# Attention and mixture of experts on one core: h's upper part computed and multiplied first, and a program end without GpSimd's drain

### What does this kernel compute?

```python
x = x + xattn(ctx, ctx, layernorm(x))     # x: 4 x 512 x 256, ctx: 4 x 64 x 256, 16 heads
xf = layernorm(x).reshape(2048, 256)
sh = gelu(einsum('nd,sdh->snh', xf, sw1) + sb1[:, None, :])          # 2 shared experts, h = 512
shared_out = (einsum('snh,shd->nd', sh, sw2) + sb2.sum(0)) / 2
topv, topi = top_k(xf @ router_w + router_b, 2)                       # 2 of 8 routed experts
h = gelu(einsum('nd,edh->enh', xf, w1) + b1[:, None, :])
y = einsum('enh,ehd->end', h, w2) + b2[:, None, :]
x = x + shared_out + sum over the token's two experts of softmax(topv) * y
```

### What was edited?

ScalarE writes `h_hi` before `g`, in the chunks and in the tiles. TensorE waits for `h_hi`, runs the products of `h_hi` with the weights' lower and upper parts (8 matmuls), then waits for `h_lo` and runs its products with the weights' upper part (4 matmuls). The waits that released the source after the second gelu now name `g`'s semaphore. The block of engine programs is opened with `no_gpsimd_drain=True`.

```diff
-        block = es.enter_context(nc.Block())
+        block = es.enter_context(nc.Block(no_gpsimd_drain=True))
...
-                    A.activation(g[:, n % 2], h_bank[n % 2], ACT.Gelu, bias=bias).then_inc(g_done, 1)
                     if n >= 2:
                         act.wait_ge(y_psum, n - 1)
                     A.activation(h_hi[:, n % 2], h_bank[n % 2], ACT.Gelu, bias=bias).then_inc(hhi_done, 1)
+                    A.activation(g[:, n % 2], h_bank[n % 2], ACT.Gelu, bias=bias).then_inc(g_done, 1)
...
-                    A.activation(four(g[:, n % 2]), hb[:, n % 2], ACT.Gelu).then_inc(g3_done, 1)
...
                     A.activation(four(h_hi[:, n % 2]), hb[:, n % 2], ACT.Gelu).then_inc(h3hi_done, 1)
+                    A.activation(four(g[:, n % 2]), hb[:, n % 2], ACT.Gelu).then_inc(g3_done, 1)
...
-                        dve.wait_ge(h3hi_done, n - 1)
+                        dve.wait_ge(g3_done, n - 1)
...
-                pe.wait_ge(hlo_done, m + 1)
+                pe.wait_ge(hhi_done, m + 1)
...
-                    for i, (a, b) in enumerate(((h_hi, s_lo), (h_lo, s_hi), (h_hi, s_hi))):
-                        last = T.matmul(y_bank[u], a[:, m % 2, u * P:(u + 1) * P], b[:, e, wc],
-                                        start=(m % CPG == 0 and i == 0), stop=(m % CPG == CPG - 1 and i == 2))
+                    for i, b in enumerate((s_lo, s_hi)):
+                        T.matmul(y_bank[u], h_hi[:, m % 2, u * P:(u + 1) * P], b[:, e, wc], start=(m % CPG == 0 and i == 0), stop=False)
+                pe.wait_ge(hlo_done, m + 1)
+                for u in range(TPG):
+                    last = T.matmul(y_bank[u], h_lo[:, m % 2, u * P:(u + 1) * P], s_hi[:, e, wc], start=False, stop=(m % CPG == CPG - 1))
...
-                        pe.wait_ge(hhi_done, n - 1)
+                        pe.wait_ge(g_done, n - 1)
...
-                        pe.wait_ge(hhi_done, CHUNKS - 1 + t)
+                        pe.wait_ge(g_done, CHUNKS - 1 + t)
...
-                    pe.wait_ge(h3lo_done, n + 1)
+                    pe.wait_ge(h3hi_done, n + 1)
...
-                        for a, b in ((h_hi, w_lo), (h_lo, w_hi), (h_hi, w_hi)):
-                            last = T.matmul(res_bank[n % 2], a[:, n % 2, c * P:(c + 1) * P],
-                                            b[:, bass.ds(e, 1), C * HF + c * D:C * HF + (c + 1) * D].squeeze(1),
-                                            start=(k == 0), stop=(k == 3 * HC - 1))
-                            k += 1
+                        for b in (w_lo, w_hi):
+                            T.matmul(res_bank[n % 2], h_hi[:, n % 2, c * P:(c + 1) * P],
+                                     b[:, bass.ds(e, 1), C * HF + c * D:C * HF + (c + 1) * D].squeeze(1),
+                                     start=(c == 0 and b is w_lo), stop=False)
+                    pe.wait_ge(h3lo_done, n + 1)
+                    for c in range(HC):
+                        last = T.matmul(res_bank[n % 2], h_lo[:, n % 2, c * P:(c + 1) * P],
+                                        w_hi[:, bass.ds(e, 1), C * HF + c * D:C * HF + (c + 1) * D].squeeze(1),
+                                        start=False, stop=(c == HC - 1))
                     last.then_inc(res_psum, 1)
```

More of the change, by code:

```diff
@@ L1114, in _ @@
                         pe.wait_ge(acc_done, NT - 2 + n + 1)
-                    k = 0
                     for c in range(HC):
-                        for a, b in ((h_hi, w_lo), (h_lo, w_hi), (h_hi, w_hi)):
-                            last = T.matmul(res_bank[n % 2], a[:, n % 2, c * P:(c + 1) * P],
-                                            b[:, bass.ds(e, 1), C * HF + c * D:C * HF + (c + 1) * D].squeeze(1),
-                                            start=(k == 0), stop=(k == 3 * HC - 1))
-                            k += 1
+                        for b in (w_lo, w_hi):
[7 more added lines that the diff above has]
+                                        start=False, stop=(c == HC - 1))
                     last.then_inc(res_psum, 1)
```

### What did one profiled run look like?

One profiled execution on the slowest core, in us unless ns is written; L12 is line 12 of the kernel. 1 busy time (PEld: TensorE's weight loads), 2 busy tenths in 40 slices (PEclk: granted clock), 3 DMA queues, 4 the chain that ended last, 5 costly groups with the idle time before them and its releaser, 6 DMA issues.

```text
span 372.7 us, 8139 instructions
## 1 busy us (share of the span) xinstructions
PE 325.5 (87%) x2306; PEld 273.8 (73%) x2306; DVE 227.8 (61%) x484; ACT 222.4 (60%) x407; POOL 188.8 (51%) x249
## 2 busy tenths in 40 slices
PE   4979987897788998758998999999999999999940
PEld 3757755565557887647997987998998988889830
DVE  0589989779526466448666455665666666566530
ACT  1266677667576766343764647666667667676530
POOL 4329899999712587768100002454544454535550
PEclk9999999999899999899999999999999999999995
DMA  7960000061000923246851302445444444544231
GB/s 255 405 263 1 3 1 30 14 200 55 2 2 7 348 87 130 100 140 180 294 186 56 129 27 47 74 71 87 66 81 76 78 81 73 85 74 71 32 44 14
DMA packets 22778, 36.93 MB, mean 99 GB/s; under 512 B 3248, under 2 KB 16944, under 8 KB 22352
## 3 DMA queue, kind: packets, MB, share of 16 engines
q1 hardware_dynamic: 14848, 25.06, 20.4%
q0 software_dynamic: 7456, 10.04, 15.5%
q10 hardware_dynamic: 432, 1.31, 1.0%
HBM read 23.21 MB, written 13.19 MB: 98 GB/s over the span
## 4 chain that ended last, share of the span: by engine, by line
PE 70%; POOL 10%; ACT 6%; DVE 5%; issue 5%; DMA 1%; ACTq 0%; DVEq 0%; POOLq 0%
PE psS L1093 15%; PE psP L1118 14%; PE psS L1044 10%; PE psS L958 6%; PE psP L958 6%; PE psS L1105 4%; POOL Pr L423 4%; PE psD L893 2%; PE psP L1019 2%; PE psD L994 2%; POOL s_lo L381 2%; PE psS L909 2%; PE psA L1006 1%; ACT PT L555 1%; ACT Pr L549 1%
## 5 line engine op out<-in xcount | busy, mean ns | idle before, releaser
L470 POOL DMA_INDIRECT out<-xres,xg x39 | 61.3, 1571 | 58.0 <-DVE xres L860 41.8
L816 DVE TENSOR_TENSOR h_lo<-g,h_hi 128x512 fp32r<-128x512 f32 x32 | 22.6, 706 | 51.0 <-ACT h_hi L576 29.0
L1118 PE MATMUL psP<-w_lo,h_hi 128*128 x156 | 47.2, 303 | 3.3 <-DVE h_lo L868 3.3
L846 DVE TENSOR_TENSOR sraw<-psS,b1T 128x512 f32<-128x512 f32 x39 | 27.0, 692 | 31.9 <-PE psS L1105 27.8
L573 ACT ACTIVATE g<-psS,sb1T 128x512 f32<-128x512 f32 x32 | 22.0, 688 | 38.9 <-PE psS L1044 34.4
L1118 PE MATMUL psP<-w_hi,h_hi 128*128 x156 | 43.8, 281 | 0.0
L1118 PE MATMUL psP<-w_hi,h_lo 128*128 x156 | 43.7, 280 | 0.0
L611 ACT ACTIVATE g<-sraw 128x512 f32<-128x512 f32 x39 | 24.6, 632 | 26.3 <-DVE sraw L846 26.2
L423 POOL TENSOR_TENSOR Pr<-Pr,inv 128x1024 f32<-128x1024 f32 x16 | 31.3, 1955 | 14.3 <-DVE inv L805 14.2
L603 ACT ACTIVATE sraw<-psS 128x512 f32<-128x512 f32 x39 | 23.3, 597 | 18.9 <-PE psS L1093 13.4
L1093 PE MATMUL psS<-w_lo,xt_hi 128*128 x78 | 34.2, 439 | 0.4 <-issue 0.2
(11 more groups left out here) (196 smaller groups left out, 933.3 us busy)
## 6 DMA issues: line engine op xcount, KB each, us to landing
wraw<-in_w SPq DMA_DIRECT2D x16, 512.0 KB, 5.5
xg<-xg_d SPq DMA_DIRECT2D x39, 130.0 KB
sraw<-in_sw SPq DMA_DIRECT2D x2, 1024.0 KB, 11.3
out<-xres SPq DMA_DIRECT2D x4, 512.0 KB
xres<-in_x SPq DMA_DIRECT2D x3, 512.0 KB, 9.6
xTs<-in_xT SPq DMA_DIRECT2D x3, 512.0 KB, 10.2
xg_d<-filler SPq DMA_DIRECT2D x8, 130.0 KB
s_free<-in_b SPq DMA_DIRECT2D x1, 1024.0 KB, 4.8
```

The costliest lines, as they stand in the source:

```text
L470: pool.indirect_dma_start(out, bass.IndirectOffsetOnAxis(ap=xg[:, t % NXB, D:D + 1].bitcast(U32), axis=0), y[:, t % NYB], None, compute_op ...
L816: V.tensor_tensor(out=h_lo[:, n % 2], in0=g[:, n % 2], in1=h_hi[:, n % 2].bitcast(F32), op=ALU.subtract).then_inc(hlo_done, 1)
L846: V.tensor_tensor(out=hb[:, n % 2], in0=four(hT_bank[n % 2]), in1=b1T[:, bass.ds(e, 1), :].squeeze(1).unsqueeze(2).to_broadcast([P, HC, P] ...
L1118: last = T.matmul(res_bank[n % 2], a[:, n % 2, c * P:(c + 1) * P], b[:, bass.ds(e, 1), C * HF + c * D:C * HF + (c + 1) * D].squeeze(1), st ...
```

### What were the times without the change?

| what | before |
|---|---|
| time, median of 3 runs | 375.81 us |
| profiled execution, its own time | 374.38 us |
| span of the profile | 372.7 us |
| TensorE (PE) busy | 325.5 us, 87% of the span |
| VectorE (DVE) busy | 227.8 us, 61% |
| ScalarE (ACT) busy | 222.4 us, 60% |
| GpSimd (POOL) busy | 188.8 us, 51% |
| second products of the tiles, L1118, PE | 3 groups of x156, 280 to 303 ns each |
| `h_lo` of the chunks, L816, DVE | x32, 706 ns each |
| `h_lo` of the tiles, L868, DVE | x39, 692 ns each |
| idle before L958 | 9.4 us, of which DVE `h_lo` ended 6.7 us |
| idle before the first group of L1118 | 3.3 us, all ended by DVE `h_lo` |

### What was expected?

TensorE was taken to limit the routed tiles, with gains only where it idled for h_lo and at the end. From 375.8 us, less 2.5 (chunks), 0.9 (last tile) and 2.0 (drain): 370.4 us, range 367.0 to 373.8.

### What happened to the run time?

The edit saved 3.5% of the run time.

The kernel takes 362.82 us with the change, the median of 10 runs (361.07 to 365.09), against 376.25 us before, the median of 10 runs (374.10 to 379.31): a ratio of 0.9646, 95% interval [0.9598, 0.9693]. That is 13.4 us less, where 5.4 us were forecast. Executions that lie more than 1.5% above the fastest of their kernel are left out of all ratios, though not of the medians, and the trace of the experiment with the chunks put back, whose execution took 374.92 us, is left out of the comparisons of traces for the same reason.

A forecast was written before the change was run, and what follows sets the result against it.

The forecast's parts named there:

- the worst-sized term: At the program's end, after the last scatter: leaving out GpSimd's drain was estimated to save 2 us, between 0 and 4.
- There the new order finds nothing to win: Routed tiles: TensorE is the limit, busy 59.76 of 60 us between 240 and 300 us, so no gain there.
- the second mis-sized term: Last tile: TensorE's 1.28 us idle for h_lo is shortened by starting on h_hi, counted as 0.9 us.
- the 1.06 us of eight matmuls early: Each stall for h_lo: 8 of 12 matmuls can run early, giving at most 1.06 us per stall.
- three waits of TensorE for `h_lo` among the chunks: Shared chunks: stalls of 2.72, 1.23 and 2.79 us, together counted as 2.5 us gained instead of 3.2.
- VectorE's routing tables: Shared chunks: VectorE also works through these during the stalls, so part of the first gain waits; 2.5 instead of 3.2 us.
- The way to slower: Tiles and chunks: wait and new addresses mid-products open 0.15 us gaps, 10.7 us in all, giving 381 us; slower chance 0.04.

### Why was the prediction wrong in size?

The direction was right: faster was given 0.70. The time was not: 370.4 us with a range from 367.0 to 373.8, against 362.82 us measured.

**The main cause of the gain is the drain, and it was the worst-sized term.** The prediction put it at 2 us, between 0 and 4, as it could not divide the 9.3 us between the last scatter and the end of the span. Of these 9.3 us it is 6.45, and the trace of the kernel before had a row for it. The page and the timeline leave out what an engine's sequencer does, but the rows of the line on which GpSimd waits for its last scatters (473), and of the one that closes the block of engine programs (113), list it (duration in ns, then the start in us):

```profile
L473 POOLq EVENT_SEMAPHORE  x2: 17/30/42, 365.7 to 365.7; - x2
L113 POOLq DRAIN  x1: 6447/6447/6447, 366.0 to 366.0; - x1
```

So the 9.3 us divide into about 2.3 us from the last scatter's end at 363.40 us to its landing, 6.45 us of drain, and some 0.5 us for the rest. With the drain alone left out the kernel took 370.31 us instead of 376.69, and only 2.64 us followed the last scatter; with the whole new order and the drain put back, 9.16 us followed it. The prediction left most of the 9.3 us to the landing of the last scatter and the closing of the program, for which 2.7 us are enough. GpSimd's own program already waits for the landing of every scatter before the drain begins, so nothing covers the drain. What it takes grows with the DMAs that GpSimd has issued since the last drain: 3.40 us behind 39 landed DMAs, 0.17 us directly after that, and 3.25 us at the end when a drain in the middle had dealt with the first half.

**"There the new order finds nothing to win", of the tiles, was wrong at both ends.** It was read from a stretch in the middle where TensorE was busy 59.76 of 60 us, and that stays true there (59.20 after). Only the last tile was counted, with 0.9 us, and that made it the second mis-sized term. The stretch from the first tile to the last scatter shrank from 144.54 to 142.34 us in the profiled pair; three traces in the old order have 144.4 to 144.6 us and four in the new one 140.4 to 142.3, a mean gain of 3.0 us. The page of the kernel before had the hint: 3.3 us idle ahead of the tiles' second products, all ended by `h_lo`. The timeline has them as three waits, 0.92 us at the first tile, 1.12 at the last but one and 1.28 at the last, of which the prediction took the last. The first tile is the clearest. TensorE's timeline before, with the last but one tile below:

```profile
223.86 0.60 PE L1105 MATMUL psS<-ident,sraw 128*128 128x128 f32 x4
225.37 0.38 PE L1118 MATMUL psP<-w_lo,h_hi 128*128 x1 [0.92 <-DVE h_lo L868]
...
355.89 0.38 PE L1118 MATMUL psP<-w_lo,h_hi 128*128 x1 [1.12 <-DVE h_lo L868]
```

and after:

```profile
220.82 0.60 PE L1107 MATMUL psS<-ident,sraw 128*128 128x128 f32 x4
221.18 0.36 PE L1119 MATMUL psP<-w_lo,h_hi 128*128 x1
```

There the pipeline of tiles is not yet filled, so the second products of the first tile stood 1.51 us behind the start of the transposes ahead of them and stand 0.36 us behind it now: 1.15 us. At the other end, from the last transposes (354.17 us before, 350.29 after) to the last scatter, 7.67 us became 6.32: 1.35 us, near the 1.06 us of eight matmuls early. These two are 2.5 us. Between them TensorE's rhythm differs by less: most tiles start 3.46 to 3.48 us apart in the new order, where the old one had many of 3.5 to 3.6; in the profiled run part of that was given back in waits of 0.4 to 0.6 us ahead of three tiles' first products, which the profile gives to no engine. Why the old order was uneven is not shown.

**The chunks: the size came out near, and is the least certain part.** The prediction counted 2.5 us for three waits of TensorE for `h_lo` among the chunks, 2.72, 1.23 and 2.79 us long. In the profiled pair TensorE began the tiles 3.03 us earlier, and over the disturbed stretch the traces average 31.3 us in the old order and 27.9 in the new. Timing doesn't settle it: with the chunks alone put back to the old order the kernel took 366.97 us (ratio 0.9748 against 0.9646 of the whole change, so 3.8 us), and with the chunks alone in the new order and the drain out it took 365.30 against 372.64 us, 7.3 us less and hardly more than the drain's 6.5. The reason for the waits was also only half read, so that the size came near is in part luck. The prediction spoke of VectorE's routing tables; before each of the waits ScalarE had stood idle, as its timeline before shows, with one row of TensorE:

```profile
152.76 0.39 PE L1044 MATMUL psS<-xt_hi,s_hi 128*128 128x512 f32 x1
153.73 0.69 ACT L573 ACTIVATE g<-psS,sb1T 128x512 f32<-128x512 f32 x1 [3.50 <-PE psS L1044]
...
159.58 0.69 ACT L573 ACTIVATE g<-psS,sb1T 128x512 f32<-128x512 f32 x1 [3.55 <-remote]
...
165.45 0.69 ACT L573 ACTIVATE g<-psS,sb1T 128x512 f32<-128x512 f32 x1 [3.57 <-PE psS L1044]
```

Such idle times of ScalarE, 0.7 to 6.8 us, stand at about 150 to 178 us in the traces of both orders, in other places each time. They set when `h_hi` comes, and so when TensorE can go on; the order only shortens what follows. What ends them is open. By the rows it is not TensorE's work: the first products that the `g` at 159.58 us reads had ended by TensorE's row at 153.15 us, 6.4 us before it began, so the releaser named in these rows does not explain the wait. In every trace GpSimd issues its scatters through this stretch one behind another; whether they are the cause was not tested.

**The way to slower did not come.** The prediction feared a gap of 0.15 us in each tile and chunk, from the second wait in the middle of the products and the addresses worked out anew for the last four. There is none where `h_lo` is ready: in a tile in the middle the last product of `h_hi` starts at 239.79 us and the first of `h_lo` at 239.91, 0.12 us apart like their neighbours, and most tiles follow each other at 3.46 to 3.48 us.

The sum then stands at 6.5 us for the drain (shown by leaving it out and putting it back, and by its row), about 3 us for the tiles (shown by the traces of both orders), and some 3 us for the chunks (likely, its size open): 12.5 us of the 13.4 measured.

### What carries over to other kernels?

Look at what lies between the last transfer and the end of the span: it was in every execution here, nothing covered it, and neither the page nor the timeline named it. The rows of the line that closes the block of engine programs did, with 6.45 us for the drain, and one run with it left out confirmed them; either says more than an estimate. Leave out such a step only where the program already waits for every transfer that it issued, as this one does. When a busy share in the middle of a pipelined loop says that an order gains nothing, price the first and the last turns by themselves; the waits are there.

### What did the runs show of the hardware?

By its own rows GpSimd's drain took 3.40 us with all 39 of its DMAs landed, 0.17 us when repeated at once, and 6.45 us behind 78 DMAs: some 0.085 us for each DMA of 128 rows (3.40 / 39 = 0.087, 6.45 / 78 = 0.083). It can be moved: with two drains in an idle stretch the kernel took 361.07 us in its one run, the lowest time that it has without them, and a drain there halved the one at the end, from 6.45 to 3.25 us. The Trainium skill, "VectorE: DVE Perf Modes", section "The DRAIN you can't avoid", speaks of drains of some 12 ns on all five engines, which the runtime puts around a program; the one measured here is another, which the block of engine programs adds at its end, and it took 6.45 us. The Trainium skill, "DMA: Bandwidth & Descriptors", section "SWDGE vs HWDGE vs iDMA", says that the descriptors of every DMA issued from GpSimd are written by its own cores into rings; a cost per DMA issued there fits that, but no run here shows what the drain does with them.

TensorE's granted clock was 0.51 from 155.9 to 158.5 us before, right behind 2.72 us in which it had stood idle, and 1.00 in most other stretches, so that wait among the chunks cost more than its own length. It was not so behind every wait: from 167.6 to 170.2 us, behind the 2.79 us of the third one, the clock was 1.00. Busy time by windows of the kernel before; the third figure from the end is the clock:

```profile
155.90:158.50 2.60, 2.60 (x12) 2.60 (x13) 1.73 (x8) 0.13 (x1) 1.98 (x2) 0.51 0.28 102
...
167.60:170.20 2.60, 2.60 (x17) 2.43 (x18) 2.53 (x10) 0.80 (x2) 2.29 (x2) 1.00 0.55 181
```

0.51 is the lower of its two levels, 1.2 of 2.4 GHz: twelve matmuls took those 2.6 us, about 0.21 us each, where they start 0.12 us apart at the full clock. The changed kernel has such a stretch too, 0.55 from 166.3 to 169.0 us behind its wait of 3.76 us, so the two profiled executions do not differ by it.
